# A mixture of experts behind an attention block, on one core: tiles of 256 rows in place of 128, with the first weights split tile by tile

## The chip, the core and the metric

One core of one Trainium2 chip runs the whole kernel in one launch. The metric is the device time of one execution in microseconds (us). Engines are named as in the profile: PE (TensorE), DVE (VectorE), ACT (ScalarE), POOL (GpSimd), SP (SyncE, here a DMA queue only).

## What is computed

4096 rows (4 x 1024) of 256 float32 numbers pass two blocks. The first is a windowed attention with layer norms. The second is a mixture of 8 experts of which each row takes the best two:

```python
raw_gate = softmax(einsum('btd,de->bte', x, gate))
topk_scores, topk_idx = jax.lax.top_k(raw_gate, 2)
mask = one_hot(topk_idx, 8).sum(axis=-2)
gate_topk = mask * raw_gate
gate_topk = gate_topk / maximum(gate_topk.sum(-1, keepdims=True), 1e-12)
h = relu(einsum('btd,edh->beth', x, W1) + b1)        # 256 -> 512
expert_out = einsum('beth,ehd->betd', h, W2) + b2    # 512 -> 256
out = einsum('bte,betd->btd', gate_topk, expert_out)
# then: x = x + layernorm(out), where the x above is layernorm(x)
```

## The kernel before

**Stages.** The rows lie on 128 partitions, 32 to each (NT). A software pipeline of 16 steps of two rows each (`run_steps`, NU = 16) computes attention, norms, logits and the choice of experts. A row's number k in the list of its expert is its slot in `rows_in`, a buffer in HBM with one list for each expert; POOL sends each row to its two slots by indirect DMA (`send`, L797: 64 of them, 128 rows each). When all rows have been sent, the mixture's stage runs over tiles of 128 rows of one expert. There are always TILES = 71 of them: 8192 / 128, and 7 more for lists that don't end at a full tile. DVE computes at the end of the first part which expert and which first row each tile has (`jobs`, L1180 to L1209). Results go back to `rows_back` by indirect DMA, and a last stage weighs and adds the two results of each row, normalizes and stores.

**Split products.** Products of the mixture are computed as three: a number is split into a high part (a cast to fp32r) and a low part (the number less its high part), and high x low, high x high and low x high are added up in PSUM. The weights of all experts are split once, ahead of the stage: w1 in the pipeline's steps (ACT L1339 casts `w1h`, POOL L671 subtracts for `w1l`, DVE for the last two), w2 at the end (ACT L1374 `w2h` in eight casts, DVE L1119 `w2l` in eight subtractions, three of them in the pipeline's last step, five after the job table).

**A tile j in the mixture's stage**, every engine in its own queue order and with semaphores between them:
- SP L408 loads the rows into `xg` (four buffers);
- PE turns them (`turn_rows`, two transposes of 128 columns into psT); ACT L434 casts to `xgh`, DVE L486 subtracts to `xgl`;
- PE `hidden`: the bias product (`sel` picks the expert's row of `bias`), then six products of 512 columns into psA; ACT L448 relu to `hr`;
- PE `turn_hidden`: four transposes into psB; ACT L441 `hTh`, DVE L511 `hTl`;
- PE `outp`: the bias product, then twelve products of 256 columns into psC; DVE L518 copies to `ysb`; POOL L551 scatters 128 rows, with the row numbers `xid` that DVE computes from the rows' last two columns in four small operations (L496 to L505).

PE's order by steps t is: turn rows of t, turn hidden of t-2, hidden of t-1, output of t-2:

```python
run_steps(pe, TILES, [(0, load_code), (0, turn_rows), (2, turn_hidden), (1, hidden), (2, outp)], 4, 4)
run_steps(act, TILES, [(0, rows_high), (2, hidden_high), (1, relu)], 4)
run_steps(v, TILES, [(0, rows_low), (2, hidden_low), (3, copy_out), (1, number), (1, weights)], 4, 4)
run_steps(pool, TILES, [(0, scatter_back)], 4)
```

The steady part is a loop of four tiles a turn. PE reads a coded number once a turn (L598) that tells the experts of the next five tiles.

## Time and profile before

| | us |
|---|---|
| median of 3 runs | 770.91 (769.98 to 771.27) |
| the profiled execution | 769.45 |
| its span, first to last instruction | 767.6 |
| PE busy | 588.6 (77%) |
| DVE busy | 538.3 (70%) |
| POOL busy | 360.2 (47%) |
| ACT busy | 283.9 (37%) |
| mean granted clock of PE | 0.860 of full speed |

The busy time is that in which an engine's instructions run, whatever for. Shares are means over stages that differ much: the pipeline of the attention goes to some 400 us, the hand-over to 434, the mixture to some 717, the end to 767.6. The clock is given as a share of 2.4 GHz; 0.50 is its lower level, 1.2 GHz.

### The profile page before, as it was taken

The numbers are of one execution on the slowest core, as the hardware profiler recorded it, in microseconds if no ns is written. First come the engines' busy times: TensorE is split into PE (matmuls) and PEld (weight loads), VectorE is DVE, ScalarE is ACT, GpSimd is POOL, SyncE is SP. The second block draws the span as 40 slices with busy tenths as digits, with TensorE's granted clock in tenths as the row PEclk, the third lists the DMA queues.
The fourth block names the chain that finished last, engine by engine and source line by source line (L and its number), as shares of the span: only waits on it lengthen the run. The fifth ranks groups of instructions, "written<-read, shape, count | busy, mean of one in ns | idle before, by whom it ended". The sixth has DMA issues, their size and how long they took to land.

```text
span 767.6 us, 14224 instructions
## 1 busy us (share of the span) xinstructions
PE 588.6 (77%) x3575; PEld 507.5 (66%) x3611; DVE 538.3 (70%) x1239; ACT 283.9 (37%) x553; POOL 360.2 (47%) x370
## 2 busy tenths in 40 slices
PE   6978978888879845776740399999999999999200
PEld 3866878778768744665630288888888888888100
DVE  7569999999899878989758254444444444444395
ACT  2542234334343312113344034444434343443284
POOL 2204555547776767777787312222222222222296
PEclk9998999999897967777665599999999999999655
DMA  8141001001111020111114212222222222221583
GB/s 301 36 96 36 28 29 28 28 28 56 56 46 43 23 82 28 56 56 55 57 59 128 73 50 70 69 69 69 69 69 69 69 69 69 69 67 50 216 326 137
DMA packets 32105, 58.16 MB, mean 76 GB/s; under 512 B 5709, under 2 KB 21224, under 8 KB 31552
## 3 DMA queue, kind: packets, MB, share of 16 engines
q1 hardware_dynamic: 24288, 38.87, 15.5%
q0 software_dynamic: 6480, 17.77, 6.5%
q10 hardware_dynamic: 1296, 1.05, 0.5%
q8 instruction: 17, 0.28, 0.1%
q14 instruction: 24, 0.20, 0.1%
HBM read 32.21 MB, written 23.94 MB: 73 GB/s over the span
## 4 chain that ended last, share of the span: by engine, by line
PE 36%; issue 19%; POOL 18%; DVE 14%; DMA 1%; ACT 1%; DVEq 1%; POOLq 0%; SPq 0%; ACTq 0%
POOL rows_in L797 6%; PE psA L616 5%; PE psA L620 4%; PE psC L616 4%; PE psA L617 4%; PE psC L620 4%; PE psC L617 4%; PE psB L683 4%; POOL wval L662 4%; DVE raw L945 3%; PE psT L683 3%; POOL ln_var L757 2%; DVE wval L662 2%; DVE prod L933 1%; PE psC L612 1%
## 5 line engine op out<-in xcount | busy, mean ns | idle before, releaser
L551 POOL DMA_INDIRECT rows_back<-ysb,xid x71 | 68.1, 959 | 219.2 <-DVE xid L505 208.2
L1447 PE MATMUL psC<-con,wval 128*128 128x128 f32 x896 | 114.5, 293 | 8.0 <-POOL wval L662 7.3
L1447 PEld LDWEIGHTS psC<-con,wval 128*128 128x128 f32 x896 | 112.8, 209 | 8.5 <-issue 8.5
L486 DVE TENSOR_TENSOR xgl<-psT,xgh 128x256 fp32r<-128x256 f32 x71 | 30.1, 424 | 116.8 <-ACT xgh L434 116.7
L662 POOL TENSOR_TENSOR wval<-fw,V 128x1536 f32<-128x1536 f32 x32 | 95.5, 3004 | 17.0 <-DVE fw L985 13.8
L933 DVE TENSOR_TENSOR prod<-Q,K 128x1792 f32<-128x1792 f32 (+1 forms) x32 | 84.0, 2630 | 0.2
L616 PE MATMUL psC<-w2l,hTh 128*128 x284 | 76.2, 302 | 0.0
L448 ACT ACTIVATE hr<-psA 128x512 f32<-128x512 f32 x71 | 42.5, 599 | 75.3 <-PE psA L620 75.3
L617 PE MATMUL psC<-w2h,hTh 128*128 x284 | 70.0, 280 | 0.0
L616 PE MATMUL psA<-w1l,xgh 128*128 x142 | 69.5, 489 | 0.5 <-issue 0.5
L797 POOL DMA_INDIRECT rows_in<-xr,slots x56 | 58.1, 1037 | 20.8 <-issue 18.7
L434 ACT CAST xgh<-psT 128x256 fp32r<-128x256 f32 x71 | 26.5, 373 | 102.4 <-PE psT L683 102.4
L511 DVE TENSOR_TENSOR hTl<-psB,hTh 128x512 fp32r<-128x512 f32 x71 | 49.1, 691 | 19.8 <-ACT hTh L441 19.8
L945 DVE TENSOR_REDUCE raw<-prod 128x112 f32<-128x1792 f32 x32 | 62.9, 2006 | 0.0
L662 DVE TENSOR_TENSOR wval<-fw,V 128x256 f32<-128x256 f32 x32 | 59.0, 1885 | 3.1 <-DVE fw L985 1.7
L617 PE MATMUL psA<-w1h,xgh 128*128 x142 | 56.6, 398 | 0.0
L616 PEld LDWEIGHTS psC<-w2l,hTh 128*128 128x128 f32 x284 | 54.4, 192 | 0.2 <-issue 0.2
L1419 PE MATMUL psA<-wqkv,early 128*128 128x256 f32 x208 | 53.7, 416 | 0.0
L617 PEld LDWEIGHTS psC<-w2h,hTh 128*128 128x128 f32 x284 | 53.6, 189 | 0.0
L757 POOL TENSOR_TENSOR ln_var<-ln_moments,con 128x2 f32<-128x2 f32 x32 | 30.6, 957 | 48.4 <-DVE ln_moments L1009 48.3
L1460 PE MATMUL psB<-wo,attT 128*128 128x256 f32 x128 | 50.7, 566 | 0.0
L683 PE MATMUL psT<-con,xg 128*128 128x128 f32 x142 | 28.7, 285 | 27.7 <-DMA xg<-rows_in 26.8
(198 smaller groups left out, 1251.3 us busy)
## 6 DMA issues: line engine op xcount, KB each, us to landing
xg<-rows_in SPq DMA_DIRECT2D x71, 129.0 KB, 2.1
yp<-rows_back SPq DMA_DIRECT2D x16, 512.0 KB, 9.8
xs<-in_x SPq DMA_DIRECT2D x4, 1024.0 KB, 11.5
w1r<-in_w SPq DMA_DIRECT2D x8, 512.0 KB, 3.6
w2r<-in_w SPq DMA_DIRECT2D x8, 512.0 KB, 3.9
out_x<-fin SPq DMA_DIRECT2D x8, 512.0 KB, 2.6
rows_in<-fill SPq DMA_DIRECT2D x11, 129.0 KB, 3.1
rows_back<-ysb,xid POOLq DMA_INDIRECT x71, 2.5
```

The lines of the kernel that those rows point to most:

```text
L551: nc.gpsimd.indirect_dma_start(rows_back, bass.IndirectOffsetOnAxis(ap=xid[:, k:k + 1], axis=0), ysb[:, k, :], None).then_inc(s_yst[k], 16)
L616: nc.tensor.matmul(bank, xh[:, c, :], wl[:, w], start=False, stop=False)
L617: nc.tensor.matmul(bank, xh[:, c, :], wh[:, w], start=False, stop=False)
L620: mm = nc.tensor.matmul(bank, xl[:, c, :], wh[:, ds(e * EW + c * n, n)], start=False, stop=(c == chunks - 1))
L662: return on.tensor_tensor(wval[:, c, lo * D:hi * D].rearrange("p (a d) -> p a d", d=DH), fw[:, c, lo * H:hi * H].rearrange("p (a o) -> p a ...
L683: mm = nc.tensor.transpose(dst[:, c * P:(c + 1) * P], src[:, c * P:(c + 1) * P], ident)
L797: nc.gpsimd.indirect_dma_start(rows_in, bass.IndirectOffsetOnAxis(ap=slots[:, g, n, i:i + 1], axis=0), rows[:, i, :], None).then_inc(s_sca ...
L933: nc.vector.tensor_tensor(prod[:, c, :].rearrange("p (w d) -> p w d", w=WIN), Q[:, ds(u * C + c, 1), 0:D] .to_broadcast([P, WIN, D]), K[:, ...
L945: nc.vector.tensor_reduce(raw[:, c, :], prod[:, c, :].rearrange("p (a d) -> p a d", d=DH), AX.X, ALU.add).then_inc(s_raw, 1)
L1419: mm = nc.tensor.matmul(bank[:, c * D:(c + 1) * D], lhsT[:, c, i, :], wqkv[:, i, n * D:(n + 1) * D], start=(i == 0), stop=(i == KC - 1))
L1447: mm = nc.tensor.matmul(psW[:, (i * C + c) * P:(i * C + c + 1) * P], wval[:, c, w * D + i * P:w * D + (i + 1) * P], ident, start=(w == 0), ...
L1460: mm = nc.tensor.matmul(psY[:, c * D:(c + 1) * D], attT[:, i, c, :], wo[:, i, :], start=False, stop=(c == C - 1 and i == KC - 1))
```

## The change

- **Tiles of 256 rows.** TM = 2 x 128. TILES is 8192 / 256 + 7 = 39. Lists, spare rows and their fills grow with it. `xg`, `xgh`, `xgl`, `hTh`, `hTl`, `ysb`, `xid` hold two blocks of 128 rows; `xg`, `ysb` and `xid` keep four buffers, as before.
- **The hidden product is turned over.** The weights are now the stationary operand (128 x 128 of `w1l` or `w1h`), and the tile's 256 turned rows the moving one. So the result is already what `turn_hidden` made, in four pieces of 128 hidden numbers x 256 rows, in two banks: 24 products of 256 columns. `turn_hidden` and the bias product are gone; b1 is added by ACT's relu as a bias operand for each partition (`b1T`, loaded at the start by a DMA of SP).
- **ACT** takes the relu in two halves of two pieces, each half then cast to `hTh`; DVE subtracts each half to `hTl` with both inputs in SBUF (`hr`, no longer PSUM).
- **w1 is split for each tile**: ACT casts 1024 columns to `w1h`, POOL subtracts to `w1l`, two buffers each. ACT (twice) and POOL (once) read the tile's expert from `jobs` for it (`value_load`, a register load).
- **w2 is split in the pipeline's steps**, where w1 was; the work for w2 at the end is gone.
- **POOL** scatters two blocks for each tile, three steps behind, after the `w1l` of the step.

```diff
-    ROOM = N + P
-    TILES = N * TOPK // P + E - 1
-    SPARE = (E - 1) * P
+    BLOCKS = 2
+    TM = BLOCKS * P
+    ROOM = N + TM
+    TILES = N * TOPK // TM + E - 1
+    SPARE = (E - 1) * TM
...
-        w1h = sb(ctx, "w1h", [P, E * EW], F32R)
+        w2h = sb(ctx, "w2h", [P, E * EW], F32R)
...
+        w1h = sb(ctx, "w1h", [P, 2, EW], F32R)
+        w1l = sb(ctx, "w1l", [P, 2, EW], F32R)
+        xg = sb(ctx, "xg", [P, 4, BLOCKS, RW])
+        xoff = sb(ctx, "xoff", [P, 3, BLOCKS])
+        xid = sb(ctx, "xid", [P, 4, BLOCKS], I32)
+        xgh = sb(ctx, "xgh", [P, 2, KC, TM], F32R)
+        xgl = sb(ctx, "xgl", [P, 2, KC, TM], F32R)
+        ysb = sb(ctx, "ysb", [P, 4, BLOCKS, D])
+        hTh = sb(ctx, "hTh", [P, 2, FC, TM], F32R)
+        hTl = sb(ctx, "hTl", [P, 2, FC, TM], F32R)
+        psH = [[psA[0], psA[1]], [psB[0], psB[1]]]
...
+            act.wait_ge(s_b1, 16)
+            act.wait_ge(s_jobs, 2)
+
             def rows_high(j, k):
                 act.wait_ge(s_xgp, j + 1)
-                need(act, s_h, j - 1)
+                need(act, s_h, 2 * j - 2)
                 k = k % 2
-                nc.scalar.copy(xgh[:, k, :, :], psT[k][:, 0:D].rearrange("p (c m) -> p c m", c=KC)) \
+                nc.scalar.copy(xgh[:, k, :, :], psT[k][:, :].rearrange("p (c m) -> p c m", c=KC)) \
                   .then_inc(s_xgh, 1)
-            def hidden_high(j, k):
-                act.wait_ge(s_hTp, j + 1)
-                need(act, s_y, j - 1)
+            act.wait_ge(s_wraw[0], 16 * E)
+
+            def tile_weights_high(j, k):
+                e = act.value_load(jobs[0:1, 0, ds(j, 1)], min_val=0, max_val=E - 1)
                 k = k % 2
-                nc.scalar.copy(hTh[:, k, :, :], psB[k][:, :].rearrange("p (c m) -> p c m", c=FC)) \
-                  .then_inc(s_hTh, 1)
-
-            def relu(j, k):
-                act.wait_ge(s_h, j + 1)
-                need(act, s_hTp, j - 1)
+                need(act, s_h, 2 * j - 2)
+                need(act, s_tl, j - 1)
+                nc.scalar.copy(w1h[:, k, :], w1r[:, ds(e * EW, EW)]).then_inc(s_th, 1)
+
+            def hidden_parts(j, k):
+                e = act.value_load(jobs[0:1, 0, ds(j, 1)], min_val=0, max_val=E - 1)
                 k = k % 2
-                nc.scalar.activation(hr[:, k, :], psA[k][:, 0:F], ACT.Relu).then_inc(s_hr, 1)
-
-            run_steps(act, TILES, [(0, rows_high), (2, hidden_high), (1, relu)], 4)
+                for n in range(2):
+                    act.wait_ge(s_h, 2 * j + n + 1)
+                    need(act, s_hTl, 2 * j + n - 1)
+                    for f in (2 * n, 2 * n + 1):
+                        at = (f % 2) * TM
+                        mv = nc.scalar.activation(hr[n][:, f % 2, :], psH[k][n][:, at:at + TM], ACT.Relu,
+                                                  bias=b1T[:, ds(e * FC + f, 1)])
+                    mv.then_inc(s_hr, 1)
+                    act.wait_ge(s_hr, 2 * j + n + 1)
+                    need(act, s_y, j - 1)
+                    nc.scalar.copy(hTh[:, k, 2 * n:2 * n + 2, :], hr[n]) \
+                      .then_inc(s_hTh, 1)
+
+            run_steps(act, TILES, [(0, tile_weights_high), (0, rows_high), (1, hidden_parts)], 4)
...
             def hidden_low(j, k):
-                v.wait_ge(s_hTh, j + 1)
                 k = k % 2
-                nc.vector.tensor_tensor(hTl[:, k, :, :].rearrange("p c m -> p (c m)"), psB[k][:, :],
-                                        hTh[:, k, :, :].bitcast(F32).rearrange("p c m -> p (c m)"),
-                                        ALU.subtract).then_inc(s_hTl, 1)
+                for n in range(2):
+                    v.wait_ge(s_hTh, 2 * j + n + 1)
+                    flat = lambda a: a.rearrange("p c m -> p (c m)")
+                    f = slice(2 * n, 2 * n + 2)
+                    nc.vector.tensor_tensor(flat(hTl[:, k, f, :]), flat(hr[n]),
+                                            flat(hTh[:, k, f, :].bitcast(F32)),
+                                            ALU.subtract).then_inc(s_hTl, 1)
             def copy_out(j, k):
                 v.wait_ge(s_y, j + 1)
-                need(v, s_yst[k], 4 * (j - k))
-                nc.vector.tensor_copy(ysb[:, k, :], psC[k % 2][:, 0:D]).then_inc(s_ys, 1)
-
-            run_steps(v, TILES, [(0, rows_low), (2, hidden_low), (3, copy_out), (1, number), (1, weights)],
+                need(v, s_yst[k], 4 * BLOCKS * (j - k))
+                nc.vector.tensor_copy(ysb[:, k, :, :].rearrange("p b d -> p (b d)"), psC[k % 2][:, :]) \
+                  .then_inc(s_ys, 1)
+
+            run_steps(v, TILES, [(0, rows_low), (1, hidden_low), (3, copy_out), (1, number), (1, weights)],
...
             def scatter_back(j, k):
                 apart(pool, (s_xid, j + 1), (s_ys, j + 1))
-                nc.gpsimd.indirect_dma_start(
-                    rows_back, bass.IndirectOffsetOnAxis(ap=xid[:, k:k + 1], axis=0),
-                    ysb[:, k, :], None).then_inc(s_yst[k], 16)
-
-            run_steps(pool, TILES, [(0, scatter_back)], 4)
+                for b in range(BLOCKS):
+                    nc.gpsimd.indirect_dma_start(
+                        rows_back, bass.IndirectOffsetOnAxis(ap=xid[:, k, b:b + 1], axis=0),
+                        ysb[:, k, b, :], None).then_inc(s_yst[k], 16)
+
+            def tile_weights_low(j, k):
+                e = pool.value_load(jobs[0:1, 0, ds(j, 1)], min_val=0, max_val=E - 1)
+                k = k % 2
+                pool.wait_ge(s_th, j + 1)
+                nc.gpsimd.tensor_tensor(w1l[:, k, :], w1r[:, ds(e * EW, EW)],
+                                        w1h[:, k, :].bitcast(F32), ALU.subtract).then_inc(s_tl, 1)
+
+            pool.wait_ge(s_jobs, 2)
+            run_steps(pool, TILES, [(0, tile_weights_low), (3, scatter_back)], 4)
...
-            pe.wait_ge(s_wlo[0], NU)
-            pe.wait_ge(s_wlo[1], E)
+            pe.wait_ge(s_wlo, NU)
             pe.wait_ge(s_bias, 7)
             def turn_rows(j, k):
                 pe.wait_ge(s_xg[k], 4 * (j - k) + 16)
                 need(pe, s_xgl, j - 1)
-                transposes(pe, xg[:, k, :], psT[k % 2], KC).then_inc(s_xgp, 1)
+                for b in range(BLOCKS):
+                    for c in range(KC):
+                        at = c * TM + b * P
+                        mm = nc.tensor.transpose(psT[k % 2][:, at:at + P],
+                                                 xg[:, k, b, c * P:(c + 1) * P], ident)
+                mm.then_inc(s_xgp, 1)
...
             def hidden(j, k):
-                apart(pe, (s_hr, j - 1),
+                apart(pe, (s_hr, 2 * j - 2),
                       (s_xgh, j + 1))
-                at, k = (k + 1) % 4 + 1, k % 2
-                product(pe, psA[k][:, 0:F], expert(j, at), xgh[:, k], xgl[:, k], w1h, w1l, KC, F, 0,
-                        lambda: apart(pe, (s_xgl, j + 1))) \
-                    .then_inc(s_h, 1)
-
-            def turn_hidden(j, k):
-                pe.wait_ge(s_hr, j + 1)
-                need(pe, s_hTl, j - 1)
+                pe.wait_ge(s_xgl, j + 1)
+                pe.wait_ge(s_tl, j + 1)
                 k = k % 2
-                transposes(pe, hr[:, k, :], psB[k], FC).then_inc(s_hTp, 1)
+                for f in range(FC):
+                    bank = psH[k][f // 2][:, (f % 2) * TM:(f % 2 + 1) * TM]
+                    for c in range(KC):
+                        w = slice(c * F + f * P, c * F + f * P + P)
+                        nc.tensor.matmul(bank, w1l[:, k, w], xgh[:, k, c, :], start=(c == 0), stop=False)
+                        nc.tensor.matmul(bank, w1h[:, k, w], xgh[:, k, c, :], start=False, stop=False)
+                        mm = nc.tensor.matmul(bank, w1h[:, k, w], xgl[:, k, c, :], start=False,
+                                              stop=(c == KC - 1))
+                    if f % 2:
+                        mm.then_inc(s_h, 1)
             def outp(j, k):
                 apart(pe, (s_ys, j - 1),
-                      (s_hTh, j + 1))
-                at, k = (k + 2) % 4, k % 2
-                product(pe, psC[k][:, 0:D], expert(j, at), hTh[:, k], hTl[:, k], w2h, w2l, FC, D, F,
-                        lambda: apart(pe, (s_hTl, j + 1))) \
-                    .then_inc(s_y, 1)
-
-            run_steps(pe, TILES, [(0, load_code), (0, turn_rows), (2, turn_hidden), (1, hidden), (2, outp)], 4, 4)
+                      (s_hTh, 2 * j + 2))
+                e, k = expert(j, (k + 2) % 4), k % 2
+                for b in range(BLOCKS):
+                    bank = psC[k][:, b * D:(b + 1) * D]
+                    rows = slice(b * P, (b + 1) * P)
+                    nc.tensor.matmul(bank, sel[:, ds(e * P, P)], bias[:, :], start=True, stop=False)
+                    for f in range(FC):
+                        w = ds(e * EW + f * D, D)
+                        nc.tensor.matmul(bank, hTh[:, k, f, rows], w2l[:, w], start=False, stop=False)
+                        nc.tensor.matmul(bank, hTh[:, k, f, rows], w2h[:, w], start=False, stop=False)
+                    if b == 0:
+                        apart(pe, (s_hTl, 2 * j + 2))
+                    for f in range(FC):
+                        mm = nc.tensor.matmul(bank, hTl[:, k, f, rows], w2h[:, ds(e * EW + f * D, D)],
+                                              start=False, stop=(f == FC - 1))
+                mm.then_inc(s_y, 1)
+
+            run_steps(pe, TILES, [(0, load_code), (0, turn_rows), (1, hidden), (2, outp)], 4, 4)
...
-        def low1_of(eng, on, u):
-            eng.wait_ge(s_whi[0], u + 1)
+        def low_of(eng, on, u):
+            eng.wait_ge(s_whi, u + 1)
             at = ds((u - 1) * (EW // 2), EW)
-            on.tensor_tensor(w1l[:, at], w1r[:, at], w1h[:, at].bitcast(F32),
-                             ALU.subtract).then_inc(s_wlo[0], 2)
+            on.tensor_tensor(w2l[:, at], w2r[:, at], w2h[:, at].bitcast(F32),
+                             ALU.subtract).then_inc(s_wlo, 2)
...
+            sp.dma_start(b1T[:, :].rearrange("p (e c o) -> p e c o", c=FC, o=1),
+                         b1.rearrange("e (c p o) -> p e c o", p=P, o=1),
+                         allow_slow_non_contiguous=True).then_inc(s_b1, 16)
...
+            def low(u, k):
                 if k % 2 == 1 and not (isinstance(u, int) and u >= NU - 3):
-                    low1_of(pool, nc.gpsimd, u)
+                    low_of(pool, nc.gpsimd, u)
             pool.wait_ge(s_cn, 15)
             run_steps(pool, NU, [(6, weigh_exp), (8, rstd3), (6, values), (7, rstd2),
-                                 (11, scatter), (12, low1)], 4)
+                                 (11, scatter), (12, low)], 4)
...
-            low2(E // 2 - 1, E)
             for u in (NU - 3, NU - 1):
-                low1_of(v, nc.vector, u)
+                low_of(v, nc.vector, u)
...
-                    act.wait_ge(s_wraw[0], (u + 1) * 8)
+                    act.wait_ge(s_wraw[1], (u + 1) * 8)
                     at = ds((u - 1) * (EW // 2), EW)
-                    nc.scalar.copy(w1h[:, at], w1r[:, at]).then_inc(s_whi[0], 2)
+                    nc.scalar.copy(w2h[:, at], w2r[:, at]).then_inc(s_whi, 2)
...
-            def high2(lo, hi):
-
-                def stage(u, k):
...
-                            at = slice(e * EW, (e + 1) * EW)
-                            nc.scalar.copy(w2h[:, at], w2r[:, at]).then_inc(s_whi[1], 1)
-                return stage
...
             run_steps(act, NU, [(1, evac_xT_ahead), (0, norm1_ahead), (2, evac_qkv), (9, norm3),
                                 (1, evac_xT_then), (8, shift_x), (6, expo),
-                                (7, high2(0, IN_PROD)), (7, evac_attT), (9, evac_x2T), (9, evac_logits),
+                                (7, evac_attT), (9, evac_x2T), (9, evac_logits),
                                 (9, keep), (11, stage_rows), (0, norm1_then),
-                                (11, high2(IN_PROD, E)), (0, connect)])
+                                (0, connect)])
```

The order of instructions on PE, from the transposes of a tile on, in the loop before (psT, psA, psB, psC are PSUM banks, `con` holds the identity):

```order
L683 MATMUL psT<-con,xg 128x128 [waits tile_low]
L683 MATMUL psT<-con,xg 128x128
L41 REGISTER_ALU [waits hidden_relu]
L683 MATMUL psB<-con,hr 128x128 [waits hiddenT_low]
L683 MATMUL psB<-con,hr 128x128 x3
L137 REGISTER_ALU
L612 REGISTER_ALU [waits tile_high,hidden_relu,const_loaded]
L612 REGISTER_ALU
L612 ISA
L612 MATMUL psA<-bias,sel 128x512
L616 ISA
L616 MATMUL psA<-w1l,xgh 128x512
```

The two transposes of the rows are followed by four of the relu's result, then by the bias product and the six products of 512 columns. In the loop of the change:

```order
L41 REGISTER_ALU [waits tile_rows_loaded0]
L625 MATMUL psT<-con,xg 128x128 [waits tile_low]
L625 MATMUL psT<-con,xg 128x128 x3
L141 ISA
L656 MATMUL psB<-xgh,w1l 128x256 [waits tile_low,tile_high,tile_weights_low,hidden_relu,const_loaded]
L657 MATMUL psB<-xgh,w1h 128x256
L658 MATMUL psB<-xgl,w1h 128x256
L656 MATMUL psB<-xgh,w1l 128x256
L657 MATMUL psB<-xgh,w1h 128x256
L658 MATMUL psB<-xgl,w1h 128x256
```

The transposes of `hr` and the bias product of 512 columns are gone, the products of the hidden layer have 256 columns and sit behind a wait for `tile_weights_low`, which POOL raises. 18 more products, six more sets of the last three rows, follow.

On POOL, the top of the loop before:

```order
L551 DMA rows_back<-ysb,xid 17408x256 [waits tile_out_copied,tile_ids,const_loaded]
L137 REGISTER_ALU
L551 DMA rows_back<-ysb,xid 17408x256 [waits tile_out_copied,tile_ids,const_loaded]
L137 REGISTER_ALU
L551 DMA rows_back<-ysb,xid 17408x256 [waits tile_out_copied,tile_ids,const_loaded]
```

Scatter follows scatter, one for each tile of 128 rows. In the change (`V` is the memory in which the jobs lie):

```order
L580 TENSOR_LOAD V
L580 ISA x2
L582 REGISTER_ALU
L583 ISA [waits tile_weights_high]
L583 TENSOR_TENSOR w1l<-w1r,w1h 128x1024
L141 REGISTER_ALU
L575 DMA rows_back<-ysb,xid 18304x256 [waits tile_out_copied,tile_ids,const_loaded]
L575 DMA rows_back<-ysb,xid 18304x256
```

Each tile's two scatters now stand behind a register load and a subtraction of 1024 columns, and the next subtraction behind them.

## Rows read from the trace of the kernel before

**Rows 1.** Windows: length; busy us (count) of PE, PEld, DVE, ACT, POOL; clock; DMA share, GB/s.
```profile
441.15:708.42 267.27, 266.34 (x1760) 229.32 (x1794) 131.85 (x487) 107.25 (x206) 65.24 (x68) 1.00 0.20 66
434.25:441.00 6.75, 5.53 (x16) 3.68 (x17) 1.72 (x7) 1.61 (x4) 0.00 (x0) 0.51 0.29 78
```

**Rows 2.** Timeline, the stage's ends: start us, duration us, engine, line, operation.
```profile
434.25 0.66 PE L683 MATMUL psT<-con,xg 128*128 128x128 f32 x2 [26.34 <-DMA xg<-rows_in]
...
441.15 0.39 PE L612 MATMUL psA<-bias,sel 128*128 128x512 bf16 x1
...
708.42 0.38 PE L612 MATMUL psA<-bias,sel 128*128 128x512 bf16 x1
...
716.16 0.96 POOL L551 DMA_INDIRECT rows_back<-ysb,xid  x1 [0.59 <-issue]
```

**Rows 3.** Timeline of one tile in the middle of the stage.
```profile
599.85 0.60 PE L683 MATMUL psB<-con,hr 128*128 128x128 f32 x4
...
600.28 0.38 PE L612 MATMUL psA<-bias,sel 128*128 128x512 bf16 x1
...
600.97 0.39 PE L616 MATMUL psA<-w1l,xgh 128*128 x1
...
601.21 0.39 PE L617 MATMUL psA<-w1h,xgh 128*128 x1
...
601.90 0.28 PE L612 MATMUL psC<-bias,sel 128*128 128x256 bf16 x1
...
602.10 0.60 ACT L448 ACTIVATE hr<-psA 128x512 f32<-128x512 f32 x1 [1.02 <-PE psA L620]
...
602.97 0.63 PE L620 MATMUL psC<-w2h,hTl 128*128 x4
```

**Rows 4.** Groups of instructions by form: ACT over the run, DVE in 480 to 700.
```profile
L434 ACT CAST xgh<-psT 128x256 fp32r<-128x256 f32 x71 | 26.5, 373 | 102.4 <-PE psT L683 102.4
...
L1307 ACT ACTIVATE xm<-xs,ln_shift 128x256 f32<-128x256 f32 x32 | 14.5, 500 | 77.9 <-POOL ln_shift L768 77.9
...
L1322 ACT COPY Q<-xn 128x512 f32<-128x512 f32 x16 | 10.0, 622 | 0.0
...
L1339 ACT CAST w1h<-w1r 128x1024 fp32r<-128x1024 f32 x8 | 8.4, 1046 | 0.6
...
L511 DVE TENSOR_TENSOR hTl<-psB,hTh 128x512 fp32r<-128x512 f32 x57 | 39.4, 692 | 12.9 <-ACT hTh L441 12.9
```

**Rows 5.** Timeline of L671 once; register work (ns min/median/max, first to last) at L671, L370.
```profile
251.72 2.36 POOL L671 TENSOR_TENSOR w1l<-w1r,w1h  x1
...
L671 POOLq FUSED_REGOPS  x4: 55/64/80, 248.1 to 377.4; - x4
...
L370 ACTq TENSOR_LOAD <-tails x4: 328/419/591, 409.1 to 413.3; - x4
```

**Rows 6.** Timeline, 401.9 to 404.7: POOL's subtraction and DVE beside it.
```profile
401.96 2.36 POOL L671 TENSOR_TENSOR w1l<-w1r,w1h 128x1024 fp32r<-128x1024 f32 x1
...
402.07 2.30 DVE L1058 TENSOR_TENSOR gl<-lgt,gmax 128x32 f32<-128x32 f32 x1
...
404.48 0.19 DVE L1060 SCALAR_TENSOR_TENSOR gq<-gl,con 128x32 f32<-128x32 f32 x1
```

**Rows 7.** Timeline, 417 to 430: POOL's last sends and DVE beside them.
```profile
417.13 5.77 DVE L1119 TENSOR_TENSOR w2l<-w2r,w2h 128x1024 fp32r<-128x1024 f32 x5
...
417.60 1.59 POOL L797 DMA_INDIRECT rows_in<-early,slots  x1 [0.30 <-issue]
...
419.50 1.96 POOL L797 DMA_INDIRECT rows_in<-early,slots  x1 [0.30 <-issue]
...
428.84 0.96 POOL L797 DMA_INDIRECT rows_in<-early,slots  x1 [0.30 <-issue]
```

**Rows 8.** A DMA queue (packets, MB, share of 16 engines), and DVE's first product.
```profile
q10 hardware_dynamic: 1296, 1.05, 0.5%
...
44.45 3.96 DVE L933 TENSOR_TENSOR prod<-Q,K 128x1792 f32<-128x1792 f32 x2
```

More of the change, by code:

```diff
@@ L354, in build @@
         w2v = w2.rearrange("e (c p) d -> p e c d", p=P)
-        parts = ((w1v, w1r, w1h, w1l), (w2v, w2r, w2h, w2l))
+        parts = ((w1v, w1r), (w2v, w2r))
         def experts(eng, body):
@@ L494, in number @@
                 need(v, s_xid, j)
[L495 to L496 removed]
+                w = xg[:, k, :, D + 1]
+                each = lambda a: a.to_broadcast([P, BLOCKS])
+                nc.vector.tensor_tensor(xoff[:, 0, :], w, each(mark[:, ds(j, 1)]),
                                         ALU.not_equal).then_inc(s_xoff, 1)
[L498 to L499 removed]
+                nc.vector.scalar_tensor_tensor(xoff[:, 1, :], w, 0.0, past[:, ds(j * BLOCKS, BLOCKS)],
+                                               ALU.is_equal, ALU.mult).then_inc(s_xoff, 1)
@@ L608, in expert @@
                 return (codes["turn"] >> (at * (E.bit_length() - 1))) & (E - 1)
-            def product(pe, bank, e, xh, xl, wh, wl, chunks, n, bias_at, low_ready):
-                nc.tensor.matmul(bank, sel[:, ds(e * P, P)], bias[:, bias_at:bias_at + n],
-                                 start=True, stop=False)
-                for c in range(chunks):
-                    w = ds(e * EW + c * n, n)
-                    nc.tensor.matmul(bank, xh[:, c, :], wl[:, w], start=False, stop=False)
-                    nc.tensor.matmul(bank, xh[:, c, :], wh[:, w], start=False, stop=False)
-                low_ready()
-                for c in range(chunks):
-                    mm = nc.tensor.matmul(bank, xl[:, c, :], wh[:, ds(e * EW + c * n, n)],
-                                          start=False, stop=(c == chunks - 1))
-                return mm
@@ L1112, in place @@
                 return stage
-            def low2(lo, hi):
-                    for e in range(lo, hi):
-                        v.wait_ge(s_whi[1], e + 1)
-                        at = slice(e * EW, (e + 1) * EW)
-                        nc.vector.tensor_tensor(w2l[:, at], w2r[:, at], w2h[:, at].bitcast(F32),
-                                                ALU.subtract).then_inc(s_wlo[1], 1)
             def split_bias(u, k):
@@ L1196, in _ @@
             jop(V_.tensor_reduce(jf[:, 1, :], jcmp[:, :, :], AX.X, ALU.add))
-            jop(V_.tensor_tensor(jf[:, 2, :], past[:, :], jf[:, 1, :], ALU.add))
+            jop(V_.tensor_tensor(jf[:, 2, :], tile_rows, jf[:, 1, :], ALU.add))
             V_.tensor_copy(jobs[:, 1, :], jf[0:1, 2, :]).then_inc(s_jobs, 1)
```

125 lines of the change are left out of this document (49 added, 76 removed).

## The prediction

> **What bounds the kernel now.** I read the busy time by stretches first. From the start of the hidden product of tile 1 to that of tile 70 (441.15 to 708.42) PE is busy 266.34 of 267.27 us at granted clock 1.00, DVE 131.85, ACT 107.25, POOL 65.24 [rows 1]: in this stage PE alone sets the time. The timeline gives the ends: first transposes at 434.25, last scatter issued at 716.16 for 0.96, so end at 717.12 [rows 2]. 69 tiles in 267.27 us are 3.873 us a tile. One tile on PE [rows 3]: four transposes of 128 columns take 0.43 from start to start (0.108 each), a 512-column product 0.24 (600.97 to 601.21), and the nine of 256 columns from 601.90 to 602.97 take 1.07, 0.117 to 0.119 each (I use 0.1175; the long ones 0.2335). 6 x 0.108 + 7 x 0.2335 + 13 x 0.1175 = 3.81; the other 0.06 is one gap of some 0.27 for every loop turn of four tiles. So a column costs the same in either width (0.46 ns), and what counts is how many there are.
>
> Ahead of this stage the timeline shows POOL sending rows back to back until 429.8 while DVE computes low parts; the first row load waits for that.
>
> **The change on PE.** A tile of 256 rows takes four transposes, 24 hidden products and 26 output products, all of 256 columns: 0.43 + 24 x 0.1175 + 26 x 0.1175 = 6.31, with a quarter of the loop gap 6.37. Removed are the hidden transposes (4 per 128 rows) and the hidden bias product (0.23), which become ACT's bias operand. 39 tiles at 6.37 are 248 us, 71 at 3.873 are 275, although 39 x 256 is 896 rows more than 71 x 128.
>
> **The new chain through the other engines.** Each tile now needs its own w1h (ACT) and w1l (POOL). POOL's 1024-column subtraction takes 2.36, and its register work was done at 248.1, over 3 us before the operation that it belongs to, so the new register loads should hide behind the scatters [rows 5]. While it runs, a DVE operation with two inputs in SBUF does not proceed: a 32-column one, elsewhere 0.19, took 2.30 beside it (402.07, ending when POOL did at 404.3) [rows 6]. The new hTl subtractions take both inputs from SBUF, so they and w1l exclude each other. I lay the steps out from the start of a tile's hidden product:
> - 12 products 1.41, handover to ACT 0.20 (bias product started at 601.90, relu at 602.10 [rows 3]): 1.61;
> - two relus of 256 columns with a bias operand. Bounds: 0.35 each start to start as the plain 256-column cast (0.373), 0.455 as the biased one (0.500 [rows 4]). I take the second, nearest in form: 0.93, so 2.54;
> - the cast to hTh from SBUF, 0.62 [rows 4], and two handovers (estimate 0.11): 3.27;
> - the first hTl, 0.69 as the one of 512 columns now [rows 4]: 3.96;
> - then w1l of the next tile gets its turn, 2.36, and with 0.12 of handovers PE may start the next hidden product at 6.44.
> POOL arrives there in time: after w1l come the second hTl 0.69, the copy of 512 columns 0.69, two scatters of 0.96 with 0.30 between, and with 0.10 of handovers w1l could start again 3.70 after it ended, shortly before that first hTl ends. The chain gives 6.44 (6.2 with the cheap relus), PE itself 6.37. I take **6.45 us a tile**. ACT's sum is 1.04 + 3 x 0.62 + 4 x 0.46 = 4.7 [rows 4], DVE's 4 x 0.69 and an estimated 0.75 for the row numbers = 3.5 beside 2.36 of lock: both below 6.45, DVE with little room. w1h is cast right behind the relus of the tile before and is not late.
>
> **The sum of the stage.** Cold start: the clock is 0.51 up to 441, 6.75 us after the first transpose [rows 1]. At that rate the first transposes, the 512-column cast and subtraction take some 3.0, then 19 of the 24 hidden products pass at half speed in 4.0, the rest in 0.6, and the next transposes: hidden product of tile 1 at 8.1 us (now 6.9). 37 x 6.45 = 238.65 to that of tile 38. Then one hidden and two output products, 2.82 + 3.06 + 3.06 = 8.94. Then copy and two scatters, 0.26 + 0.69 + 0.10 + 2.22 = 3.27 (now one scatter). In all 258.96 against 717.12 - 434.25 = 282.87: **-23.9**. The load of a 256-row tile lands later than that of 129 KB: +0.3, a guess between 0 and twice its 2.1.
>
> **Before the stage.** Between 417.60 and 428.84 POOL issues seven scatters; those that meet a DVE subtraction take 1.59 to 1.96 instead of 0.96 [rows 7]: each stands still until the DVE operation under way ends. The w2 subtractions (five here, three earlier) and their eight ACT casts are removed; w2 takes the place of w1 in the loop at the same price, and two subtractions on DVE stay. With only the first scatter stretched, six intervals of 1.265 replace 11.24 us by 8.22: **-3.0**. Smaller bias splitting (256 columns, not 768) and shorter job tables (39 columns, not 71) ahead of it free POOL of three or four small stretches: -1.0, between 0 and -2. The Trainium skill (SBUF — State Buffer, Who interferes with whom) reasons that a `tensor_tensor` on VectorE takes only the read interface of the shared pair and leaves descriptor generation alone. By that rule the 3.0 would not come; the 1.96 beside 0.96 in this trace speaks against it.
>
> The biases b1 come by a new DMA of 128 x 32 single elements in SP's queue, ahead of the K halo. The second hardware queue's 1296 mostly small packets took 0.5% of 16 x 767.6, 47 ns each [rows 8]; 4096 of them over 16 engines are 12 us, after the input loads, so by about 33 us. DVE first needs the halo at 44.45 [rows 8]. Cost 0, if the cover goes up to 5. The doubled fills of list ends and spare rows lie beside POOL's sends: 0.
>
> **Total**: -23.9 + 0.3 - 3.0 - 1.0 = -27.6. Made against the profiled execution's 769.45 this is 741.9. The three runs have a median of 770.91, 1.46 above it, so I forecast **743.4**.
>
> **Rivals.**
> 1. **POOL and DVE in turn.** If the first hTl runs just when a scatter starts, that scatter stands still as in [rows 7], up to 0.69, and w1l slips: then w1l 2.36, hTl 0.69, copy 0.69, scatters 2.22, handovers 0.2 and 0.69 close a ring of 6.85 to 6.9. For it: my schedule has only 0.3 between. Against: the second scatter starts ahead of the hTl. 37 x 0.45 = +17: 760.
> 2. **POOL's register load is exposed, and the kernel gets slower.** Place: between the second scatter and w1l. If POOL does not look past an indirect DMA, the load (0.42 on ACT, up to 0.59 [rows 5], with its register arithmetic some 0.6) joins the ring of rival 1: 7.5 a tile, 37 x 1.05 = +39: 782. It decides from 27.6 / 37 = 0.75 above 6.45, that is 7.2 a tile. Against it is the register work at 248.1.
> 3. **The halo waits for the bias DMA**, with packets dearer than 47 ns: +5, 748.
> 4. **The scatters were not held up by DVE's subtractions**, so that these go for nothing: +3, 746. The skill's sentence above is this case. It has little chance beside four stretched scatters in a row.
> 5. **The chain does not bind**, relus are cheap: 6.38 a tile, 740.8; part of my forecast's own range.
> That the change doesn't do what it says (transposes or low parts still there) is excluded by the order of instructions.
>
> **How the numbers follow.** Forecast (738 to 749, with rival 5) 0.70; rival 1 0.17; rival 2 0.06; rival 3 0.04; rival 4 0.03. The range 738 to 761 leaves out rival 2 and the worst of rival 1. A measurement of this kernel tells 0.2%, 1.5 us, from no change. Only rival 2 ends above 772.4; between 769.4 and 772.4 falls a bad mix of 1 and 3, 0.01. Faster 0.93, same 0.01, slower 0.06.
>
> **What the changed profile would show.** Right: from 10 us into the stage some 6.45 us from one hidden product to the next, PE busy over 97% at clock 1.00, w1l starting when the first hTl ends, no PE transposes of hr; the seven last sends 1.27 apart but for one; first transposes near 430.5; PE ending some 255.7 us later. Wrong: PE waiting on w1l for more than 0.2 a tile; w1l starting 0.6 after the second scatter with nothing on DVE (rival 2); scatters of over 0.96 in the stage (rival 1); the DVE products starting later than 44.5 (rival 3); a clock below 1.00 in the stage, which would break the 0.1175.

## The result, and the profile after

The changed kernel takes 759.88 us (median of 4 runs, 759.24 to 761.51); the kernel before took 770.46 us beside it (4 runs). The ratio is 0.9865, 95% interval 0.9845 to 0.9885: faster by 10.6 us, 1.35%, where 27.6 were forecast. The profiled execution took 759.29 us, with a span of 757.5.

The stage's ends, from the timeline of the changed kernel (start us, duration us, engine, line, operation). Line 625 is the row transposes, 656 a hidden product with w1l, 575 the scatter of results. They answer to [rows 2].

```profile
428.99 1.09 PE L625 MATMUL psT<-con,xg 128*128 128x128 f32 x4 [23.63 <-DMA xg<-rows_in]
...
436.07 0.36 PE L656 MATMUL psB<-xgh,w1l 128*128 128x256 f32 x1
...
692.70 0.36 PE L656 MATMUL psA<-xgh,w1l 128*128 128x256 f32 x1 [0.44 <-POOL w1l L583]
...
705.85 0.96 POOL L575 DMA_INDIRECT rows_back<-ysb,xid  x1 [0.30 <-issue]
```

Against the forecast's terms: first transposes 428.99, where 434.25 stood before (-5.3; forecast -3.7 with the load). Hidden product of tile 1 after 7.1 (forecast 8.1). From there to tile 38 256.6 us (forecast 238.65): **6.94 a tile on the mean, not 6.45**. From there to the end of the last scatter, 706.81, 14.1 (forecast 12.2). The stage takes 277.8, not 259.0. Behind it nothing changed: 50.7 us to the end of the span, before 50.5. So the miss is one term, the pace.

A window in the middle of the stage (busy us of PE, PEld, DVE, ACT, POOL; granted clock), the groups of the new work there, and PE's wait. They answer to [rows 1] and to the group of hTl in [rows 4].

```profile
480.00:640.00 160.00, 149.51 (x1226) 143.15 (x1226) 127.33 (x183) 100.57 (x181) 101.75 (x69) 1.00 0.23 74
...
L583 POOL TENSOR_TENSOR w1l<-w1r,w1h 128x1024 fp32r<-128x1024 f32 x23 | 55.0, 2392 | 0.6
L575 POOL DMA_INDIRECT rows_back<-ysb,xid x46 | 47.8, 1040 | 58.0 <-DVE xid L524 50.0 <-issue 7.9
L533 DVE TENSOR_TENSOR hTl<-V,hTh 128x512 fp32r<-128x512 f32 x22 | 47.3, 2149 | 18.8 <-ACT hTh L465 18.7
L533 DVE TENSOR_TENSOR hTl<-K,hTh 128x512 fp32r<-128x512 f32 x23 | 39.9, 1734 | 7.7 <-ACT hTh L465 7.7
...
PE psA L656 <- POOL w1l L583: 10.4, 11, 1.4
```

PE is idle for 10.5 of 160 us at clock 1.00, and 10.4 of it is put down to w1l: 11 waits, one in every second tile, and none for an hTl. The busy time hides a part of the loss: in the other tiles PE waits for w1l too, 0.26 us, while the transposes before it still count as busy (w1l of 585.74 ends at 588.15, the product starts at 588.29). The two hTl subtractions take 2149 and 1734 ns on the mean for an operation of 690. POOL is busy for only 102 of 160 us, yet w1l comes too late: POOL itself waits, 58 us ahead of its scatters. That is the picture of a ring: a chain of waits through several engines that closes on itself, so that no engine in it is full.

Two tiles of it, DVE and POOL (hTl is line 533, its halves in V and K; copy 540; w1l 583; scatter 575; 524 is the row numbers' last step):

```profile
578.98 3.10 DVE L533 TENSOR_TENSOR hTl<-K,hTh 128x512 fp32r<-128x512 f32 x1 [0.70 <-ACT hTh L465]
582.01 0.68 DVE L540 COPY ysb<-psC 128x512 f32<-128x512 f32 x1
...
585.07 3.64 DVE L533 TENSOR_TENSOR hTl<-V,hTh 128x512 fp32r<-128x512 f32 x1 [1.08 <-ACT hTh L465]
588.63 0.68 DVE L533 TENSOR_TENSOR hTl<-K,hTh 128x512 fp32r<-128x512 f32 x1
589.23 0.68 DVE L540 COPY ysb<-psC 128x512 f32<-128x512 f32 x1
...
579.14 2.38 POOL L583 TENSOR_TENSOR w1l<-w1r,w1h 128x1024 fp32r<-128x1024 f32 x1
583.47 0.98 POOL L575 DMA_INDIRECT rows_back<-ysb,xid  x1 [1.95 <-DVE xid L524]
584.76 0.96 POOL L575 DMA_INDIRECT rows_back<-ysb,xid  x1 [0.30 <-issue]
585.74 2.41 POOL L583 TENSOR_TENSOR w1l<-w1r,w1h 128x1024 fp32r<-128x1024 f32 x1
590.69 0.98 POOL L575 DMA_INDIRECT rows_back<-ysb,xid  x1 [2.55 <-DVE xid L524]
591.98 1.31 POOL L575 DMA_INDIRECT rows_back<-ysb,xid  x1 [0.30 <-issue]
593.32 2.38 POOL L583 TENSOR_TENSOR w1l<-w1r,w1h 128x1024 fp32r<-128x1024 f32 x1
```

Follow the end of each step to the start of the next. In the short half (579.14 to 585.74, 6.60 us) w1l runs 2.38; the second hTl, begun just before it, stands still and ends 0.56 after it (582.08); the copy ends at 582.69; the first scatter starts 0.78 after that, the second ends at 585.72, and w1l follows. In the long half (585.74 to 593.32, 7.58) it is the first hTl that stands still, so the second (0.68) also lies between w1l and the copy, and the second scatter takes 1.31 beside another hTl. A pair of 14.2 us is repeated through this window: 579.14 to 607.41 are four tiles, 7.07 each. The release "DVE xid L524" is a wait for several semaphores, and xid does end 0.13 ahead of the scatter; that it is the copy which comes last is shown below, by the run with the copy first.

Not all 37 steps go like this. From tile 1 on four take 6.40, before a w1l first comes late, and three more take 6.39 to 6.50 after 621.43, where one hTl did not stand still. The other 30 take 7.06 on the mean, which gives the 6.94.

### The profile page after: what moved, and what is told of

Read it like the earlier page. It is cut to its first block, busy times and chain, and to the rows that moved or that the text cites. A ratio compares the mean times of both kernels' runs of the same rounds, so it can differ in the third digit from the quotient of the medians.

```text
span 757.5 us, 13789 instructions
## 1 busy us (share of the span) xinstructions
PE 564.6 (75%) x3870; PEld 514.4 (68%) x3871; DVE 596.8 (79%) x1047; ACT 339.4 (45%) x645; POOL 458.7 (61%) x417
## 4 chain that ended last, share of the span: by engine, by line
issue 29%; POOL 25%; DVE 18%; PE 10%; ACT 3%; DMA 2%; POOLq 2%; DVEq 1%; ACTq 0%; SPq 0%
POOL rows_in L836 6%; POOL w1l L583 5%; POOL wval L698 4%; DVE raw L986 3%; POOL rows_back L575 3%; PE psA L656 2%; DVE wval L698 2%; POOL ln_var L796 2%; DVE hTl L533 2%; PE psA L658 2%; PE psA L657 2%; DVE prod L974 1%; DVE ysb L540 1%; ACT hTh L465 1%; DVE zs L1005 1%
## 5 line engine op out<-in xcount | busy, mean ns | idle before, releaser
L575 POOL DMA_INDIRECT rows_back<-ysb,xid x78 | 79.7, 1022 | 97.0 <-DVE xid L524 83.5
L533 DVE TENSOR_TENSOR hTl<-V,hTh 128x512 fp32r<-128x512 f32 x39 | 74.8, 1918 | 36.8 <-ACT hTh L465 36.6
L583 POOL TENSOR_TENSOR w1l<-w1r,w1h 128x1024 fp32r<-128x1024 f32 x39 | 93.2, 2391 | 13.0 <-ACT w1h L450 12.2
L673 PE MATMUL psC<-w2l,hTh 128*128 x312 | 83.8, 302 | 0.0
L674 PE MATMUL psC<-w2h,hTh 128*128 x312 | 77.5, 282 | 0.0
L533 DVE TENSOR_TENSOR hTl<-K,hTh 128x512 fp32r<-128x512 f32 x39 | 63.1, 1618 | 14.3 <-ACT hTh L465 14.3
L656 PE MATMUL psA<-xgh,w1l 128*128 128x256 f32 x160 | 47.2, 295 | 13.7 <-POOL w1l L583 13.6
L1335 ACT ACTIVATE xm<-xs,ln_shift 128x256 f32<-128x256 f32 x32 | 14.5, 500 | 82.7 <-POOL ln_shift L807 82.7
L678 PE MATMUL psC<-w2h,hTl 128*128 x312 | 49.6, 281 | 0.0
L450 ACT CAST w1h<-w1r 128x1024 fp32r x39 | 41.0, 1051 | 12.0 <-issue 11.7
```

Source lines behind the costliest of these rows:

```text
L533: nc.vector.tensor_tensor(flat(hTl[:, k, f, :]), flat(hr[n]), flat(hTh[:, k, f, :].bitcast(F32)), ALU.subtract).then_inc(s_hTl, 1)
L575: nc.gpsimd.indirect_dma_start(rows_back, bass.IndirectOffsetOnAxis(ap=xid[:, k, b:b + 1], axis=0), ysb[:, k, b, :], None).then_inc(s_yst[ ...
L583: nc.gpsimd.tensor_tensor(w1l[:, k, :], w1r[:, ds(e * EW, EW)], w1h[:, k, :].bitcast(F32), ALU.subtract).then_inc(s_tl, 1)
L656: nc.tensor.matmul(bank, w1l[:, k, w], xgh[:, k, c, :], start=(c == 0), stop=False)
L673: nc.tensor.matmul(bank, hTh[:, k, f, rows], w2l[:, w], start=False, stop=False)
L674: nc.tensor.matmul(bank, hTh[:, k, f, rows], w2h[:, w], start=False, stop=False)
```

## Experiments

Theory T: the ring (w1l, hTl that stands still, copy, 0.78, two scatters, w1l) sets the pace; it closes because the scatters of a step wait for a copy that DVE makes behind that hTl. Rivals: L, the standing still itself sets it, whatever stands behind hTl on DVE; R, POOL's register load ahead of w1l; or neither POOL nor the port.

**The scatters one step later.**

```diff
-            run_steps(pool, TILES, [(0, tile_weights_low), (3, scatter_back)], 4)
+            run_steps(pool, TILES, [(0, tile_weights_low), (4, scatter_back)], 4)
```

> The two scatters of a tile on POOL one step later (lag 4, not 3), so that they follow a w1l whose step's copy they need not wait for. Theory T (a ring of w1l, stuck hTl, copy, 0.78 us to the first scatter, two scatters, w1l sets 7.09 us a tile): the ring opens, POOL has at most 2.39 + 0.78 + 0.98 + 0.31 + 1.31 + 0.03 = 5.8 us of work a tile, PE sets the pace at 6.37 to 6.45: 759.9 - 37 x 0.68 = 735 us (733 to 737), and the first scatter's start tells whether the 0.78 us after a copy belongs to the wait (then it starts some 0.1 us after w1l) or to the scatter (0.78 after w1l). Rival L (the port alone, an hTl that stands still for w1l, sets the pace): nothing changes, 757 to 762 us. Rival R (POOL's register load is exposed ahead of w1l): w1l starts 0.6 us after the second scatter; with lag 4 POOL has 6.4 us of work, 736 to 742 us.

739.99 us, ratio 0.9598 (0.9558 to 0.9638), 5 us above what T gave. PE is busy 160.00 of the 160.00 us, and from tile 1 to tile 38 236.2 us pass, 6.38 a tile as expected. The 5 us are an error of the expectation: it took 37 tiles at 7.09 for the change, which needs 6.94 on the mean. The next two expectations have the same error. Timeline of POOL and DVE in this kernel:

```profile
574.80 0.69 DVE L533 TENSOR_TENSOR hTl<-K,hTh 128x512 fp32r<-128x512 f32 x1 [0.70 <-ACT hTh L465]
...
576.59 2.40 DVE L524 TENSOR_TENSOR xid<-xoff,xg 128x2 int32<-128x2 f32 x1
...
576.58 2.39 POOL L583 TENSOR_TENSOR w1l<-w1r,w1h 128x1024 fp32r<-128x1024 f32 x1 [1.64 <-ACT w1h L450]
579.12 0.99 POOL L575 DMA_INDIRECT rows_back<-ysb,xid  x1 [0.15 <-DVE xid L524]
```

T holds and L falls: now a DVE operation of two columns (mostly the third or the fourth of the row numbers) stands still, 2.2 to 2.4 us in place of 0.16, beside w1l in 23 of the window's 25 tiles, and costs nothing, since no scatter waits for what stands behind it. w1l waits for its w1h (1.64), so it is early. The scatter starts 0.15 us after w1l when its copy is long done: the 0.78 belongs to the wait for a copy, not to the scatter.

**The copy ahead of the subtractions.**

```diff
-            run_steps(v, TILES, [(0, rows_low), (1, hidden_low), (3, copy_out), (1, number), (1, weights)],
+            run_steps(v, TILES, [(0, rows_low), (3, copy_out), (1, hidden_low), (1, number), (1, weights)],
```

> DVE copies the finished tile's sums ahead of the two hTl subtractions of its step instead of behind them. T: the copy no longer stands behind the hTl that waits for w1l, the scatters follow w1l at once, 6.37 to 6.45 us a tile: 735 us (733 to 738). Rival L: hTl still stands still for w1l, 757 to 762 us. A third possibility: the copy now holds hTl back from the output product (0.68 us later), which costs PE up to 0.3 us a tile: 745 us.

739.64 us, ratio 0.9594 (0.9566 to 0.9622). The stage in this kernel:

```profile
480.00:640.00 160.00, 160.00 (x1354) 157.62 (x1353) 78.43 (x200) 111.52 (x201) 108.86 (x76) 1.00 0.26 83
...
437.01 0.37 PE L656 MATMUL psB<-xgh,w1l 128*128 128x256 f32 x1
...
673.24 0.28 PE L656 MATMUL psA<-xgh,w1l 128*128 128x256 f32 x1
```

The ring is open at another place, and the result is the same: from tile 1 to tile 38 236.2 us, 6.38 a tile. Both hTl take 693 ns now, and DVE is busy 78 us where it was 127, although the window holds two tiles more: standing still made up 56 us of the 127 (22 x 1.46 and 23 x 1.04). One exchange of two entries on one engine gives 20 us. This run also tells what a scatter waits for:

```profile
572.81 0.68 DVE L540 COPY ysb<-psC 128x512 f32<-128x512 f32 x1
...
574.28 0.99 POOL L575 DMA_INDIRECT rows_back<-ysb,xid  x1 [0.77 <-DVE ysb L540]
```

The row numbers of this tile were ready long before, and the scatter starts 0.79 behind the copy's end as in the change. So the 0.78 runs from the copy and not from xid.

**Both together:**

> The scatters a step later and the copy ahead of the subtractions, together. Both alone came to PE's pace (PE busy 160.00 of 160.00 us, 6.40 us a tile). T: nothing more to gain, 738 to 741 us. Another outcome, 735 us or less, would mean that something of the ring was left in each.

739.62 us, ratio 0.9594 (0.9578 to 0.9610), PE busy 160.00 of 160.00 and again 236.2 us from tile 1 to tile 38. Nothing of the ring was left in either.

**w1l on DVE.** `tile_weights_low` moves from POOL to DVE, behind `rows_low`, with `v` and `nc.vector` for `pool` and `nc.gpsimd`.

```diff
-            run_steps(v, TILES, [(0, rows_low), (1, hidden_low), (3, copy_out), (1, number), (1, weights)],
+            run_steps(v, TILES, [(0, rows_low), (0, tile_weights_low), (1, hidden_low), (3, copy_out), (1, number), (1, weights)],
...
-            run_steps(pool, TILES, [(0, tile_weights_low), (3, scatter_back)], 4)
+            run_steps(pool, TILES, [(3, scatter_back)], 4)
```

> The low part w1l of each tile's weights is computed by DVE (1.2 us for 1024 columns) and not by POOL. T: POOL has only scatters left, no hTl stands still, DVE has 3.5 + 1.2 = 4.7 us of work a tile: 6.37 to 6.45 us a tile, 735 us (732 to 738). T and L agree here; if instead the time stays near 760 us, the pace comes from neither POOL nor the port (PE or the chain from the hidden product through ACT).

743.80 us, ratio 0.9648 (0.9620 to 0.9676), above the expected 732 to 738. PE is again busy 160.00 of 160.00, w1l takes 1237 ns, and tile 1 to tile 38 take the same 236.2 us. The 4 us above the runs before lie ahead of that: first transposes at 431.50 (429.23 in the run with the copy first), which is within what this start varies by from one variant to the next, and then a wait of 1.60 for w1l, which on POOL was computed before the first rows came and here stands behind `rows_low`. Beside w1l on DVE a scatter takes up to 2.01 us; here nobody waits for it.

**No register load on POOL.**

```diff
-                e = pool.value_load(jobs[0:1, 0, ds(j, 1)], min_val=0, max_val=E - 1)
+                e = 0
```

> POOL reads expert 0's weights for every w1l, so that it loads no register for the tile's expert (the low parts of the other experts are left wrong: the results are not the reference's). T and L: the load lies beside the scatters, nothing changes, 758 to 762 us. Rival R (the load is exposed between the second scatter and w1l): 0.4 to 0.6 us a tile less, 738 to 745 us.

762.58 us, ratio 0.9891 (0.9863 to 0.9920): no gain, 0.6 above the range of T. Four tiles still take 28.3 us in the middle of the stage, and w1l still starts 0.02 to 0.03 behind the second scatter. Rival 2 of the prediction falls: the load was hidden.

**hTl from the sums in PSUM.**

```diff
-                    nc.vector.tensor_tensor(flat(hTl[:, k, f, :]), flat(hr[n]),
+                    nc.vector.tensor_tensor(flat(hTl[:, k, f, :]), psH[k][n][:, 0:2 * TM],
...
-                apart(pe, (s_hr, 2 * j - 2),
+                apart(pe, (s_hTl, 2 * j - 2),
```

> hTl reads the hidden sums in PSUM in place of the relu's output in SBUF (it leaves out bias and relu in the low part, so the results are not the reference's); the order of the engines' work is that of the change. T: a subtraction with one input in PSUM should not stand still for w1l, as xgl has that form; then the copy ends earlier, the ring is w1l 2.39 with the copy beside it, 0.78 at most and two scatters 2.3, so under 6.4 us: PE's pace, 736 to 741 us. If this form stands still as well: 757 to 762 us.

741.53 us, ratio 0.9618 (0.9598 to 0.9637), 0.5 above the range of T, and 236.2 us from tile 1 to tile 38. Timeline of this run, and below it one line of the change, where w1l ran from 451.61 to 454.01:

```profile
576.17 2.41 POOL L583 TENSOR_TENSOR w1l<-w1r,w1h 128x1024 fp32r<-128x1024 f32 x1
576.83 0.69 DVE L533 TENSOR_TENSOR hTl<-psA,hTh 128x512 fp32r<-128x512 f32 x1 [1.81 <-ACT hTh L465]
```

```profile
452.35 2.22 DVE L533 TENSOR_TENSOR hTl<-V,hTh 128x512 fp32r<-128x512 f32 x1 [1.88 <-ACT hTh L465]
```

The same operation begins 0.66 into a w1l, but with one input in PSUM: it takes 0.69 us. In the change one that began 0.74 into it took 2.22 and ended 0.56 behind it; those that began ahead of w1l took up to 3.6. So what stands still is a DVE operation with both inputs in SBUF, and without it the ring opens as well (PE 160.00 of 160.00), although the scatters still follow the copy by 0.78.

**The subtractions ahead of the stage, put back.** The forecast took 3.0 us from five subtractions that DVE no longer makes beside POOL's last sends [rows 7]. Five of 1024 columns (w1r less w2h into hTl, overwritten later) were put back there, each waiting for the one before:

```diff
...
+            for n in range(5):
+                at = slice(n * EW, (n + 1) * EW)
+                nc.vector.tensor_tensor(hTl[:, 0, :, :].rearrange("p c m -> p (c m)"), w1r[:, at],
+                                        w2h[:, at].bitcast(F32), ALU.subtract).then_inc(s_again, 1)
+                v.wait_ge(s_again, n + 1)
```

> The change, with five subtractions of 1024 columns from SBUF (w1r less w2h, into hTl, which is overwritten later) put back on DVE at the place from which the change takes five, ahead of the mixture. The prediction's step (each holds up a scatter under way): the last sends show four scatters of 1.6 to 2.0 us and the first transposes come 3 to 4 us later after the first send of the last set than 15.9 us: 763 us (762 to 764). Rival (scatters are not held up by tensor_tensor): sends all 0.96 us, 760 us.

762.49 us, ratio 0.9898 (0.9876 to 0.9920), and the times alone would have passed for a success. The trace says no: one send of 1.96, as without them, and all beside the five at 0.96; the 16 last sends took 20.97 us (20.99 in the change). But the last four of the five each began 0.02 to 0.04 us after the start of a send (the first began inside the send of 1.96), since their waits had set them 1.26 us apart, beside sends 1.265 apart:

```profile
418.11 6.26 DVE L1251 TENSOR_TENSOR hTl<-w1r,w2h 128x1024 fp32r<-128x1024 f32 x5
...
419.36 1.23 DVE L1251 TENSOR_TENSOR hTl<-w1r,w2h 128x1024 fp32r<-128x1024 f32 x1
...
417.06 1.96 POOL L837 DMA_INDIRECT rows_in<-early,slots  x1 [0.30 <-issue]
...
419.33 0.96 POOL L837 DMA_INDIRECT rows_in<-early,slots  x1 [0.30 <-issue]
```

So a second form, with the two tiles hTl and xgl in turn as output and no wait for the one before:

> As the five subtractions put back, but without a wait of each for the one before it (they write to two tiles in turn, both overwritten later), so that they follow one another 1.14 us apart, as the five that the change takes away did, and not 1.25 us apart as in the run with the waits, where every subtraction began 0.02 to 0.04 us behind a send. Phase theory (a send that begins inside a DVE subtraction waits for its end; one that begins just ahead of it does not): at 1.14 us against 1.265 us the sends fall inside the subtractions, two to four of them take 1.6 to 2.0 us, and the 16 last sends take 22 to 24 us in place of 21.0. If all but one stay at 0.96, the five had nothing to do with the 3.3 us that the sends gained.

```profile
418.12 1.21 DVE L708 TENSOR_TENSOR w2l<-w2r,w2h 128x1024 fp32r<-128x1024 f32 x1
419.25 1.21 DVE L1253 TENSOR_TENSOR hTl<-w1r,w2h 128x1024 fp32r<-128x1024 f32 x1
420.39 1.21 DVE L1253 TENSOR_TENSOR xgl<-w1r,w2h 128x1024 fp32r<-128x1024 f32 x1
...
418.20 1.96 POOL L837 DMA_INDIRECT rows_in<-early,slots  x1 [0.30 <-issue]
420.46 1.97 POOL L837 DMA_INDIRECT rows_in<-early,slots  x1 [0.30 <-issue]
422.74 1.96 POOL L837 DMA_INDIRECT rows_in<-early,slots  x1 [0.30 <-issue]
```

763.98 us, ratio 0.9905 (0.9878 to 0.9933). Each send that begins inside a subtraction (418.20, 0.08 into the one of 418.12) ends 0.83 after that subtraction (419.33 + 0.83 = 420.16). Three sends are held, and the 16 take 22.97 us, 2.0 more than with the same five subtractions one phase further. The evidence is these lines, one profile of each form; the times of the two (761.02 to 764.45 and 762.29 to 765.33) overlap and would not tell them apart. What holds is neither "always" nor "never", but which of the two begins first.

**The output bias on DVE.** PE alone sets the pace once the ring is open, so its work was cut: two of its products a tile add b2. In the kernel with the copy first, DVE adds it as it copies, from a copy of b2 broadcast over the partitions, which SP loads once at the start of the stage (`xid` moves to other memory to make room).

```diff
-                    nc.tensor.matmul(bank, sel[:, ds(e * P, P)], bias[:, :], start=True, stop=False)
...
-                nc.vector.tensor_copy(ysb[:, k, :, :].rearrange("p b d -> p (b d)"), psC[k % 2][:, :]) \
+                nc.vector.tensor_tensor(
+                    ysb[:, k, :, :], psC[k % 2][:, :].rearrange("p (b d) -> p b d", b=BLOCKS),
+                    bb[:, ds(e * D, D)].rearrange("p (o d) -> p o d", o=1).to_broadcast([P, BLOCKS, D]),
+                    ALU.add).then_inc(s_ys, 1)
```

> The copy ahead of the subtractions as before, and the output bias is added by DVE as it copies the sums (tensor_tensor of PSUM and a broadcast copy of b2 in SBUF) in place of two products of 256 columns a tile on PE. T says that PE alone sets the pace now: 6.40 - 2 x 0.1175 = 6.17 us a tile, 739.6 - 37 x 0.235 = 731 us (729 to 733). Rival (the chain from the hidden product over relu, cast, hTl to the next tile binds at 6.4): 738 to 741 us. Rival (the added SBUF input makes the copy stand still for w1l, 1.5 to 2.4 us): still within DVE's free time if once a tile; 731 to 742 us.

733.30 us, ratio 0.9509 (0.9493 to 0.9524), just above the 729 to 733 of T; four tiles take 24.6 us, 6.14 each, PE busy 160.00 of 160.00. The chain through ACT does not bind at 6.4. The pace came out as expected (tile 1 to tile 38 in 226.8 us, 9.4 fewer); what is missing lies ahead of it: first transposes at 431.71, and the hidden product of tile 1 9.3 after them, where it was 7.8 in the run with the copy first. The granted clock was still 0.50 between 436 and 440 here. With the preparation of the old bias removed as well:

> The output bias on DVE as in the run before (733.3 us), and now without the work that made the bias for PE: three loads of b2, the table sel, and five small DVE operations ahead of the mixture. PE's pace in the mixture stays as it is (6.17 us a tile), so 731 to 734 us: at most 1 to 2 us less, within what the stage ahead of the mixture varies by.

733.43 us, ratio 0.9514 (0.9492 to 0.9536): no difference. The two are the fastest kernels here, 37 us below the kernel before and 26 below the change.

## Why the prediction was wrong

**The pace, +18 us: the step that failed.** It is the sentence "with 0.10 of handovers w1l could start again 3.70 after it ended, shortly before that first hTl ends". Two things in it are wrong. The handover from the copy to the first scatter is 0.78, not 0.10; I took it from other pairs of engines, although the trace of before shows this one, in the tile of [rows 3]: the copy ends at 602.12 (601.71 + 0.41), and the scatter starts at 602.91, 0.79 later.

```profile
601.71 0.41 DVE L518 COPY ysb<-psC 128x256 f32<-128x256 f32 x1
...
602.91 0.96 POOL L551 DMA_INDIRECT rows_back<-ysb,xid  x1 [2.85 <-DVE xid L505]
```

And hTl was given the port ahead of w1l because it was ready first; in the changed kernel w1l has it and hTl waits for all of it. Then hTl moves behind w1l in the schedule, and the copy, which DVE makes behind hTl, with it: DVE's order of work turns the wait for the port into a ring through POOL. It takes both. In the run with hTl from PSUM the handover is still 0.78, nothing stands still, and the pace is PE's. With the standing still but a handover of 0.10, the halves of 6.60 and 7.58 would be 5.92 and 6.90, 6.41 on the mean (an estimate from the lines of the change), about PE's pace again.

Rival 1 named a ring through the same operations, with a chance of 0.17 and a time of 760 (measured 759.9), but for another reason: a scatter waits for hTl. Such scatters are there (1.31 and 1.23 in the long halves), but they are 0.3 of 7.58; what closes the ring is the copy behind the hTl that stands still, and the 0.78. Its 6.9 a tile meets the mean of 6.94 by some luck; in the middle of the stage it is 7.07.

**PE's price: right.** 0.1175 us a product of 256 columns at clock 1.00; with the ring open PE needs 6.38 a tile, forecast 6.37. The clock stayed at 1.00.

**The chain of 6.44: not there.** Relus took 0.84 for the pair (0.93 taken), and its last link, w1l behind the first hTl, was not in the traces: no w1l waits for an hTl, and in the runs with the scatters later or the copy first it waits for w1h alone. The pace of 6.38 is that of rival 5.

**Cold start and end.** 7.1 in place of 8.1: the granted clock was 0.50 only up to 434.1, 5.1 us after the first transposes, not the 6.75 taken from before. 14.1 in place of 12.2: PE's last product ends 9.8 after that start and not 8.9, and the last two scatters stand in a queue of six, so that the first of the two begins 1.36 after its copy ends and not 0.10.

**Ahead of the stage, -5.3 against -3.7.** The 16 last sends take 20.99 in place of 24.32: -3.3, forecast -3.0. The mechanism stands, with the condition that the two runs with five subtractions showed; so a part of the size is a matter of phase. In the variants with the same instructions up to there these sends took 19.96 to 21.09, with at most one of them longer than 1.2. The Trainium skill (SBUF — State Buffer, Who interferes with whom) reasons that `tensor_tensor` leaves descriptor generation alone; the sends of 1.96 in the second of these runs, beside 0.96 in the first, speak against it as a rule for this chip. Which part of a send waits, no run here shows. Another -2.6 is an earlier start of these sends, where the forecast had -1.0 from smaller work ahead of them, and here I can claim nothing: between the variants of the changed kernel, with the same instructions up to there, that start lies anywhere from 402.42 to 405.69. The profiled run of the change (402.89) is an early one. Why it varies is open. The first transposes follow the last send later by 0.7 (5.1 in place of 4.45), forecast 0.3.

**The bias DMA: cost 0, as forecast.** DVE's first product starts at 44.55, before at 44.45 [rows 8].

**What stays open.** Why w1l has the port before it starts. In the change an hTl that began up to 0.24 us into a step's second scatter ran freely, and all but one of those that began 0.30 or more into it waited for the w1l behind it, although they had begun first; it looks as if POOL took the port for its next operation while the scatter was ending, but no experiment here moved that boundary.

## What to carry to other kernels

When an operation can be shut out by another engine, ask what stands behind it in its own queue and who waits for that: waits of over 2 us in nearly every tile cost nothing in the run with the scatters a step later, and waits of mostly 2.4 to 3 us cost 20 us where the copy that POOL waited for stood behind them. Schedule what another engine waits for ahead of what can be shut out, or give the other engine a step of slack; either one sufficed. This ring showed itself by engines that were all partly idle and by a pace that alternated, and the number to take for each handover is the one between that pair of engines, in the trace.
